# Gathering transposed softmax blocks with eight transfers of 256 KB a half head

**Profiler page.** How to read it: one execution, slowest core, us unless ns; L and a number is a source line. 1 busy time by engine, 2 the same in 40 slices (tenths; PEclk the granted TensorE clock), 3 DMA queues, 4 the chain that set the end, 5 groups by cost and what they waited for, 6 DMA issues and landing times.

```text
span 1720.3 us, 22223 instructions
## 1 busy us (share of the span) xinstructions
PE 1567.6 (91%) x6496; PEld 1158.5 (67%) x6496; DVE 993.3 (58%) x1290; ACT 764.7 (44%) x1222; POOL 715.5 (42%) x523
## 2 busy tenths in 40 slices
PE   5988888898888888888975999999999999999999
PEld 3656565565655666665653777787878778787877
DVE  7788788888788877878872643332323233332312
ACT  5666667676666766666653411212121221212120
POOL 3778778787777878787852000000000000000000
PEclk9999999999999999999997999999999999999999
DMA  5889898988889888888877312040212112030202
GB/s 175 253 258 284 244 284 248 281 268 265 271 255 282 251 282 243 283 254 272 258 241 225 111 58 90 9 138 0 98 49 80 66 41 105 0 112 34 98 1 74
DMA packets 128155, 294.22 MB, mean 171 GB/s; under 512 B 34432, under 2 KB 39552, under 8 KB 128128
## 3 DMA queue, kind: packets, MB, share of 16 engines
q1 hardware_dynamic: 128128, 293.87, 54.7%
HBM read 125.87 MB, written 33.69 MB: 93 GB/s over the span
## 4 chain that ended last, share of the span: by engine, by line
PE 47%; SPq 39%; issue 6%; DMA 5%; DVE 1%; POOL 1%; ACT 1%; ACTq 0%; POOLq 0%
SPq L223 32%; PE scores L928 20%; PE scores L971 10%; PE attended L989 10%; PE spare L1008 2%; DMA gains<-gain 2%; DMA x_res<-in_x 1%; SPq L234 1%; DMA pt<-pb 1%; SPq L239 1%; SPq L229 1%; PE scores L943 1%; PE scores L946 1%; SPq L201 1%; SPq L215 1%
## 5 line engine op out<-in xcount | busy, mean ns | idle before, releaser
L342 POOL TENSOR_TENSOR pt_lo<-pt,pt_hi 128x512 fp32r<-128x512 f32 (+1 forms) x256 | 399.4, 1561 | 173.9 <-ACT pt_hi L411 173.3
L418 ACT ACTIVATE probs<-scores,neg_max 128x1024 f32<-128x1024 f32 x256 | 284.5, 1111 | 205.7 <-DVE neg_max L571 205.5
L571 DVE TENSOR_REDUCE neg_max<-scores 128x1 f32<-128x1024 f32 x256 | 311.8, 1218 | 104.2 <-PE scores L517 103.5
L580 DVE STREAM_TRANSPOSE pb<-probs 128x1024 f32<-128x1024 f32 x256 | 316.3, 1236 | 43.7 <-DMA pt<-pb 43.6
L853 POOL TENSOR_TENSOR rstd<-var_eps,minus_half 128x1 f32<-128x1 f32 x28 | 17.2, 614 | 609.3 <-DVE var_eps L1054 609.3
L517 PE MATMUL scores<-k_hi,q_hi 128*128 128x512 f32 x512 | 236.6, 543 | 23.2 <-ACT probs L418 14.0
L539 PE MATMUL attended<-pt_hi,v_hi 128*128 128x512 f32 x320 | 140.5, 439 | 123.5 <-POOL pt_lo L342 123.4
L411 ACT ACTIVATE pt_hi<-pt 128x512 fp32r<-128x512 f32 (+1 forms) x256 | 186.6, 729 | 93.9 <-DMA pt<-pb 86.1
L928 PE MATMUL scores<-nt_hi,w_hi 128*128 128x512 f32 x512 | 200.8, 392 | 2.5 <-DVE w_lo L1079 2.5
L872 ACT ACTIVATE hidden<-scores,b_col 128x512 f32<-128x512 f32 x64 | 44.2, 690 | 351.0 <-PE scores L928 351.0
L928 PE MATMUL scores<-nt_lo,w_hi 128*128 128x512 f32 x512 | 200.2, 391 | 0.0
(11 more groups left out here) (95 smaller groups left out, 2640.5 us busy)
## 6 DMA issues: line engine op xcount, KB each, us to landing
pt<-pb SPq DMA_DIRECT2D x1024, 128.0 KB, 2.7
x_raw<-in_x SPq DMA_DIRECT2D x32, 512.0 KB, 7.2
k_raw<-in_ctx SPq DMA_DIRECT2D x32, 512.0 KB, 4.8
gain_row<-gains SPq DMA_DIRECT2D x64, 256.0 KB, 4.4
x_res<-in_x SPq DMA_DIRECT2D x32, 512.0 KB, 6.9
x<-x_out SPq DMA_DIRECT2D x64, 256.0 KB, 4.5
first_n<-x SPq DMA_DIRECT2D x32, 512.0 KB, 3.5
result<-x SPq DMA_DIRECT2D x64, 256.0 KB, 3.7
```

The costliest lines, as they stand in the source:

```text
L342: nc.gpsimd.tensor_tensor(pt_lo[2 * parity + half][:, :, keys, :], pt[2 * parity + half][:, :, keys, :], as_f32(hi[half][q][:]), ALU.subtr ...
L418: nc.scalar.activation(probs[j % 2][:], scores[j % 2][:], ACT.Exp, bias=neg_max[:, j:j + 1], accum_out=row_sum[b][:, j:j + 1]).then_inc(s_ ...
L571: nc.vector.tensor_reduce(neg_max[:, j:j + 1], scores[j % 2][:], AX_X, ALU.max, negate=True).then_inc(s_max, 1)
L580: nc.vector.transpose(pb[half][:, :, j % HALF, :], probs[j % 2][:]).then_inc(s_blocks, 1)
```

**Timings so far.**

- median of 3 runs: 1733.92 us (1733.26 to 1735.15)
- profiled execution: 1722.16 us, its span 1720.3 us
- granted TensorE clock, mean: 0.992 of full speed
- TensorE (PE) busy: 1567.6 us, 91%
- VectorE (DVE) busy: 993.3 us, 58%
- ScalarE (ACT) busy: 764.7 us, 44%
- GpSimd (POOL) busy: 715.5 us, 42%
- gathers `pt<-pb`: 1024 of 128 KB, 2.7 us from issue to landing
- chain that ended last: 32% of the span at the gathers' issue line, L223

**Task.**

```python
def xattn(q, k, v, gamma):          # B=4; q = layernorm(x), k = v = ctx; 8 heads of 128 rows, L = 1024
    qk = jnp.einsum('bhdq,bhdl->bhql', qh, kh) * (1 / sqrt(128))
    sm = jax.nn.softmax(qk, axis=-1)
    return gamma * jnp.einsum('bhql,bhdl->bhdq', sm, vh).reshape(B, Dv, Lq)
...
x = x + xattn(layernorm(x), ctx, ctx, gamma)
x = x + ffn(layernorm(x), U, V, W1, b1, W2, b2)
```

**Modification.** Each gather now takes one query quadrant of 32 partitions and two key groups, 256 KB, and writes every second partition of the destination, 64 in all, instead of one key group, 128 KB, and every fourth partition. There are eight gathers a half head instead of sixteen, and the count that the waits expect is halved. A row of 4 KB goes to another partition than before, and the host orders the columns of `ctx_t` to match.

```diff
--- before.py
+++ after.py
@@ -168,7 +168,7 @@
     s_f_n = [sem(f"s_f_n{k}") for k in range(FIRST)]
     s_turn, s_hi, s_lo = shared["s_turn"], shared["s_hi"], shared["s_lo"]
     first_n = shared["first_n"]
-    GATHERS = QB * QB * 16
+    GATHERS = 2 * QB * 16
 
     def first_place(u):
 
@@ -218,11 +218,11 @@
 
             sp.wait_ge(s_blocks, n + 4 * half + 4)
             dst = pt[2 * parity + half]
-            for g in range(QB):
+            for pair in range(2):
                 for a in (0, 2, 1, 3):
-                    sp.dma_start(dst[g:P:QB, a, :, :].rearrange("p k n -> p (k n)"),
-                                 pb[half][SB * a:SB * a + SB, JB * g:JB * g + JB, :, :].rearrange(
-                                     "p k j c -> p (k j c)")).then_inc(s_gather[half], 16)
+                    sp.dma_start(dst[pair:P:2, a, :, :].rearrange("p k n -> p (k n)"),
+                                 pb[half][SB * a:SB * a + SB, 2 * JB * pair:2 * JB * (pair + 1), :, :].rearrange(
+                                     "p (g k) j c -> p g (k j c)", g=2)).then_inc(s_gather[half], 16)
 
         def send_gain(h, half):
             sp.wait_ge(s_gain, h * 2 + half + 1)
@@ -1285,7 +1285,7 @@
     U, V = np.asarray(inputs["L0_ffn_U"]), np.asarray(inputs["L0_ffn_V"])
     experts, _, rank = U.shape
 
-    ctx_t = ctx.reshape(heads, P, 4, D // P, P // 4).transpose(0, 4, 2, 3, 1)
+    ctx_t = ctx.reshape(heads, P, 2, 2, D // P, P // 4).transpose(0, 5, 3, 2, 4, 1)
     arrays = {
         "x": x.reshape(B * S, D),
         "ctx": ctx.reshape(B * S, D),
```

**Outcome.** Change in run time: -3.0%.

The changed kernel takes 1683.9 us (median of 4 runs, 1679.82 to 1685.4) against 1734.54 us, a ratio of 0.9699 with a 95% interval of 0.9673 to 0.9725: 3.0% faster. The profiled executions lie closer together, 1683.6 against 1720.3 us of span, since that of before was 12 us faster than its median. So the traces account for 36.7 us of the difference.

What follows compares the result with a forecast made beforehand. The prediction took the attention stage's issuing queue as the limit, with TensorE next; a head going from 27.46 to about 25.8 us saves 1.6 us over 32 heads, 51 us, so 1733.9 - 51 gives 1683 us, range 1652 to 1728.

Steps and rivals of the forecast that it cites:

- The time: Whole kernel: forecast 1683 us, range 1652 to 1728 us; chance of faster 0.77, within 0.2% 0.13, slower 0.10.
- the last step of the sum: Attention stage: a head expected at about 25.8 us, chosen between 24.5 and 27.46 us.
- two bounds: Period of a head in attention: 24.5 us from TensorE's busy time, and 27.46 us as before the change.
- two of its terms: Attention gathers: some 10 us less queue time a head, and a half head landing some 4 to 5 us earlier.
- The limit before: Attention stage: the queue issuing transfers sets the pace, 27.46 us a head with two sixteen-issue bursts of 10.37 and 10.06 us.
- The price of an issue: Attention gathers: about 0.64 us per issue, kept for the larger gathers, so a half head is issued in 5.1 us.
- The landing: Attention gathers: a half head's 2 MB at 414 GB/s take 5.1 us and land some 4 to 5 us earlier.
- The gain a head: Attention stage: 1.6 us less for each of 32 heads, 51 us in all.
- The road to no gain: Attention gathers: issue priced by SBUF-side rows, about 1.28 us with twice the partitions; kernel 1736 us; chance of slower 0.10.

**Why the prediction was right, and where it was not.**

**The time.** The prediction said 1683 us; 1683.9 was measured, and the direction and range held. That the two agree within 1 us is luck: the last step of the sum was a choice between two bounds, and two of its terms were mis-sized.

**The limit before: right.** It said that SyncE's queue, kept full by 32 gather issues of 0.64 us in a head of 27.46 us, set the pace. In the chain that ended last the queue's part fell from 39% of the span to 3%, its waits for work from 100 to 850 us rose from 12.8 to 112.7 us, and a head now takes 26.3 to 26.6 us. The run that shows it best is the changed kernel with four tiny transfers of 2 KB behind each burst: these use up 2.2 to 4.9 us of queue time (median 2.7). A head took 27.49 us again, the queue's waits fell to 26.5 us, and the kernel took 0.9964 of the time before, so 2.6 of the 3.0 points went. The gathers landed as in the changed kernel (below). With eight of them it took 1.060, and a head 32.5 us. That is the main cause of the gain: the change took queue time away from a full queue.

**The price of an issue: half right.** The prediction took 0.64 us as a price per issue that neither rows nor bytes make. Sixteen gathers of 64 rows of 2 KB showed just that, 0.60 us each. The first two issues of a burst also keep it whatever their size: 0.56 and 0.59 us with 256 KB, 0.56 and 0.60 us with 512 KB (medians from 100 to 850 us). But the prediction kept 0.64 us for all eight of the 256 KB gathers, and this step failed: later ones take 0.96 us (median; eight of ten between 0.64 and 1.37), and a burst 7.5 us and not 5.1. The queue's bursts gave back 5.4 us a head, not 10. It was enough: all issues of a head filled 24.8 of 27.46 us of the queue before and fill 19.8 of 26.56 us after, below TensorE's 24.5.

The profiler's time of a DMA issue covers the wait for the shared descriptor generator, the generation and the semaphore's push, and not the movement of data, says the Trainium skill (Perfetto Trace Analysis, DMA Instruction — HWDGE). The rows agree in that a gather's issue takes 0.875 us and its landing 4.6.

**The landing: mis-sized.** It said that a half head lands 4 to 5 us earlier because its 2 MB move at 414 GB/s. From a burst's first issue to its last landing took 12.3 us before and takes 11.3 us after (medians of the bursts from 100 to 850 us), 1.0 us less. ScalarE's wait for gathers fell by 23 us in a window of 800, from 77.0 to 53.6. The rate does occur: in the first burst of a head eight gathers follow 512 KB loads, and the first six landed 0.63 us apart, with 418 GB/s moved from 533 to 535 us. But there the first landed only 6.3 us after its issue, behind the loads. In the second burst, with no load in front, the eight landed between 540.6 and 547.8 us, 1.02 us apart, or some 257 GB/s. Whether the issues or the transfers set that pace no run shows. The row from which the prediction took 414 GB/s has the transfer engines busy all the time (share 1.02). Its issues kept their pace in spite of that, as it said, but what they had issued stood in line.

**What the transfers allow.** The gathers read 32 partitions each (a quadrant), and neighbours in the queue read different quadrants. With the order turned so that neighbours read the same quadrant, nothing else being changed, the kernel took 0.998 of the time before, although its queue had time to spare (waits of 72.2 us, where the kernel before had 12.8). Its bursts held the queue longer, 8.6 us (median) against 7.5, and landed 12.5 us after their first issue. With one gather of 512 KB for each quadrant the kernel took 1.007, its queue waited 121 us, and ScalarE waited 95.8 us for gathers in a window of 800 us, against 77.0 before and 53.6 in the changed kernel; a half head landed after 12.9 us. With four tiny transfers behind each burst it landed after 10.9 us, and still the gain was nearly gone. So the change needed both: queue time given back, and gathers that don't land later. Either one undone takes nearly all of the gain.

By the Trainium skill (SBUF — State Buffer, Door 1: The DMA port swizzle) partitions 0 to 63 share eight of sixteen DMA ports and 64 to 127 the other eight. The order 0, 2, 1, 3 changes sides with each gather, and the turned order, 0, 0, 2, 2, 1, 1, 3, 3, only with every second. The loss would fit that rule if neighbouring gathers run at the same time; no run took ports apart from quadrants, so this is not shown.

**The gain a head.** Predicted were 1.6 us for each of 32 heads. The traces show 39.2 us between the first and the last gather issued, 1.2 us a head, and the medians 50.6 us in all. The prediction reached its 51 us by taking 25.8 us, a value between 27.46 us and TensorE's 24.5; the heads of the trace took 26.3 and 26.6. TensorE's busy share rose from 87.1 to 90.6%, and what holds the rest is the order of work between engines, with GpSimd 26% of the chain. The traces differ by 14 us less than the medians; 12 of these are the profiled run of the kernel before, 1722.16 us where its other runs took 1733.26 us and more. Why it was faster no trace shows.

**The road to no gain.** It named an issue priced by its rows, 1.28 us with twice the partitions. The sixteen gathers of 64 rows rule it out: at that price their burst would take some 20 us; it took 10.3.

**Open.** With a tiny transfer between the gathers, the gathers' issues still took 0.9 us and the kernel 1.089. What an issue then waits for is not known, and neither is how much of the 512 KB kernel's loss came with its lower granted clock (0.95 to 0.98 in the stage). The turned order makes both the issues longer and the landing later; how much of its loss each brings was not taken apart.

**What to carry to other kernels.**

When one queue's issues fill the period of a loop, count issues before bytes: halving the gathers' issues here gave 3.0%, and four tiny transfers put back took nearly all of it away. Look at the issuing queue's own waits: 12.8 us of 750 meant a full queue, 112.7 one with time left. Then see what the freed queue runs into. A bigger transfer gives back part of its saving in longer issues (0.60 us became 0.88), and past a point (512 KB here) a half head lands later and the gain is gone. Here it also paid to keep neighbours in the queue on different quadrants of partitions.

**What the runs showed of the hardware.**

- A transfer of 2 KB is not free in a full queue: eight behind a burst took 4.4 to 6.4 us, and eight between gathers stretched a burst from 7.5 to between 11.4 and 13.0 us in two bursts.
- The issue of a gather takes 0.60 us with 32 rows of 4 KB and with 64 rows of 2 KB, and the first two of a burst take 0.56 to 0.60 us with 256 and with 512 KB; a 512 KB load over 128 partitions mostly takes 0.35 to 0.41 us. No run shows what makes the gather dearer.
- From the third of a burst on, the issue of a gather takes 0.9 to 1.0 us with 256 KB (median by place in the burst), and the third takes 2.6 us with 512 KB.
- The order of source quadrants in the queue alone was worth about 2.8% of this kernel (0.998 against 0.970).
